# Folds of three layers moved ahead of the steady slots, and three output turns moved from TensorE to DMA

**Profile.** One profiled execution on the slowest core, in us unless ns is written; L12 is line 12 of the kernel. 1 busy time (PEld: TensorE's weight loads), 2 busy tenths in 40 slices (PEclk: granted clock), 3 DMA queues, 4 the chain that ended last, 5 costly groups with the idle time before them and its releaser, 6 DMA issues.

```text
span 382.7 us, 6888 instructions
## 1 busy us (share of the span) xinstructions
PE 359.8 (94%) x2147; PEld 184.2 (48%) x2147; DVE 335.1 (88%) x653; ACT 295.3 (77%) x502; POOL 255.5 (67%) x276
## 2 busy tenths in 40 slices
PE   1999999999999999999999999999999999999950
PEld 0544555555555555555555555555555555544530
DVE  6989888889889899999988878999997899998885
ACT  3677777777888788889888886878878887777773
POOL 1895555555565567678657585888876666688673
PEclk9999999999999999999999999999999999999985
DMA  8668655445555756776533222475534332244314
GB/s 237 146 110 180 123 118 119 95 110 111 118 131 130 142 119 138 150 152 137 112 66 74 55 56 57 84 137 110 111 83 76 63 57 57 55 84 111 82 29 137
DMA packets 126644, 40.79 MB, mean 107 GB/s; under 512 B 93072, under 2 KB 126480, under 8 KB 126608
## 3 DMA queue, kind: packets, MB, share of 16 engines
q1 hardware_dynamic: 126080, 40.09, 50.4%
q10 hardware_dynamic: 528, 0.26, 0.2%
HBM read 13.34 MB, written 4.19 MB: 46 GB/s over the span
## 4 chain that ended last, share of the span: by engine, by line
PE 87%; DVE 8%; ACT 2%; issue 1%; DMA 1%; DVEq 0%; SPq 0%; ACTq 0%
PE P_r L377 9%; PE P_r L379 9%; PE P_r L378 9%; PE P_z L379 9%; PE P_z L378 9%; PE P_z L377 9%; PE P_agg L394 4%; PE P_agg L392 4%; PE P_hn L377 4%; PE P_in L378 4%; PE P_in L377 4%; PE P_in L379 4%; PE P_hn L379 4%; PE P_hn L378 4%; DMA w_sb<-in_w_T 1%
## 5 line engine op out<-in xcount | busy, mean ns | idle before, releaser
L1003 POOL TENSOR_TENSOR e_sb<-z_sb,hT 128x512 f32<-128x512 f32 x80 | 101.9, 1273 | 95.6 <-ACT z_sb L528 95.4
L1011 POOL TENSOR_TENSOR h_parts<-hT,h_parts 128x512 f16<-128x512 f32 x79 | 93.3, 1181 | 21.1 <-ACT h_parts L558 19.9
L528 ACT ACTIVATE z_sb<-P_z,bias_rz,scale 128x512 f32<-128x512 f32 x80 | 62.2, 778 | 50.7 <-PE P_z L379 50.5
L689 DVE SCALAR_TENSOR_TENSOR t_sb<-P_hn,scale,r_sb 128x512 f32<-128x512 f32 x80 | 59.8, 748 | 29.9 <-ACT r_sb L537 29.5
L542 ACT ACTIVATE P_in<-P_in,columns_sb,scale 128x512 f32<-128x512 f32 x80 | 59.9, 748 | 12.7 <-DVE P_in L695 12.1
L537 ACT ACTIVATE r_sb<-P_r,bias_rz,scale 128x512 f32<-128x512 f32 x80 | 62.3, 779 | 6.7 <-PE P_r L379 4.8
L674 DVE SCALAR_TENSOR_TENSOR P_in<-z_sb,P_in 128x512 f32<-128x512 f32 x80 | 55.3, 691 | 8.9 <-ACT P_in L542 8.3
L681 DVE SCALAR_TENSOR_TENSOR hT<-P_in,scale,e_sb 128x512 f32<-128x512 f32 x80 | 59.3, 741 | 0.1
L695 DVE TENSOR_TENSOR P_in<-P_in,t_sb 128x512 f32<-128x512 f32 x80 | 55.2, 690 | 0.4
L700 DVE TENSOR_TENSOR g_lo<-P_agg,g_hi 128x512 f16<-128x512 f32 x80 | 54.4, 680 | 0.0
L549 ACT CAST g_hi<-P_agg 128x512 f16<-128x512 f32 x80 | 46.3, 579 | 1.7 <-PE P_agg L394 1.7
(11 more groups left out here) (138 smaller groups left out, 730.2 us busy)
## 6 DMA issues: line engine op xcount, KB each, us to landing
adj_sb<-in_adj SPq DMA_DIRECT2D x16, 256.0 KB, 3.5
nodes<-in_x SPq DMA_DIRECT2D x16, 256.0 KB, 3.1
out_h<-nodes SPq DMA_DIRECT2D x15, 256.0 KB, 2.5
hT<-in_xT SPq DMA_DIRECT2D x12, 256.0 KB, 3.3
h_nodes<-h_parts SPq DMA_TRANSPOSE x79, 3.1
raw<-in_xT SPq DMA_DIRECT2D x4, 256.0 KB, 5.4
w_sb<-in_w_T SPq DMA_DIRECT2D x1, 384.0 KB, 4.3
wT_sb<-in_weightT SPq DMA_DIRECT2D x1, 320.0 KB, 4.9
```

The lines of the kernel that those rows point to most:

```text
L528: nc.scalar.activation(z_sb[step % 2][:, :], P_z[:, :], ACT.Sigmoid, bias=column(bias_rz, 1), scale=scale_col(step, OUT)).then_inc(s_zsig, 1)
L689: nc.vector.scalar_tensor_tensor(out=t_sb[step % 2][:, :], in0=P_hn[:, :], scalar=scale_col(step, BHN), in1=r_sb[step % 2][:, :], op0=ALU. ...
L1003: nc.gpsimd.tensor_tensor(e_sb[step % 2][:, :], z_sb[step % 2][:, :], hT[TILE[step]][:, :], ALU.mult).then_inc(s_e, 1)
L1011: nc.gpsimd.tensor_tensor(lo(h_parts[buf(step)]), hT[TILE[step]][:, :], hi(h_parts[buf(step)]), ALU.subtract).then_inc(s_hlo, 1)
```

**Old kernel.**

| | value |
|---|---|
| time, median of 3 runs | 384.07 us (383.62 to 654.67) |
| profiled execution: its own time | 384.5 us |
| span in the profile | 382.7 us |
| PE busy | 359.8 us (94%) |
| DVE busy | 335.1 us (88%) |
| ACT busy | 295.3 us (77%) |
| POOL busy | 255.5 us (67%) |
| POOL busy in the two slices from 334.9 to 354.0 us | 8 tenths |
| mean granted TensorE clock | 0.984 |
| chain that ended last: PE, DVE, ACT | 87%, 8%, 2% |

**Reference program.**

```python
def _gru_cell(m, h, w_ih, w_hh, b_ih, b_hh):
    gi = m @ w_ih.T + b_ih
    gh = h @ w_hh.T + b_hh
    i_r, i_z, i_n = jnp.split(gi, 3, axis=-1)
    h_r, h_z, h_n = jnp.split(gh, 3, axis=-1)
    r = jax.nn.sigmoid(i_r + h_r)
    z = jax.nn.sigmoid(i_z + h_z)
    n = jnp.tanh(i_n + r * h_n)
    return (1.0 - z) * n + z * h
...
    A = (adj != 0).astype(x.dtype)
    h = x
    for l in range(weight.shape[0]):
        m = jnp.einsum('bnd,de->bne', h, weight[l])
        agg = jnp.einsum('bij,bid->bjd', A, m)
        h = _gru_cell(agg, h, w_ih, w_hh, b_ih, b_hh)
    return h * mask[..., None]
...
x = _layernorm(x + _L0_gnn_ref(x, adj, nodemask, ...), axis=-1)   # eps 1e-5
```

**Modification.** The folds of layers 2 and 3 are made in the prologue, in place of two groups of three idle transposes, into the banks P_in[0] and P_z; that of layer 4 is made in slot 1, between its state products and its aggregate products. For layers 1 to 4 ScalarE now writes the scaled fold in float32 to SBUF (`fold_full`), and the banks are free again. The high halves are copied from there on ScalarE (`full_high`), the low halves are made on GpSimd (`full_low`) where VectorE made them. Ranks 8 to 10 are split, turned by DMA transpose and joined like ranks 0 to 7. The batches of the normalization are (0-4), (5-8), (9-10) in place of (0-4), (5-7), (8-10), and the slots of splits, residuals, statistics, chain and normalization are set anew: GpSimd normalizes up to four column blocks in a slot where it was three.

```diff
--- before.py
+++ after.py
@@ -96,44 +96,43 @@
     PRODUCTS = {17: 4, 20: 5, 46: 6, 47: 7}
     START = {16: 5, 17: 6, 19: 7, 21: 8, 22: 9, 23: 10, 42: 11, 43: 12, 44: 13, 45: 14, 46: 15}
     ADJACENCY = {9: 5, 10: 6, 11: 7, 14: 8, 15: 9, 16: 10, 27: 11, 28: 12, 31: 13, 33: 14, 34: 15}
-    FOLD = {6: 2, 8: 3, 10: 4}
-    FOLD_HIGH = {0: 1, 7: 2, 9: 3, 11: 4}
-    FOLD_LOW = {4: 1, 8: 2, 10: 3, 12: 4}
+
+
+    TAKEN = [2, 3, 1, 4]
+    FOLD_HIGH = {2: 1, 7: 2, 9: 3, 11: 4}
+    FOLD_LOW = {3: 1, 8: 2, 10: 3, 12: 4}
 
     RAMP = 5
     RAW = range(1, LANES)
-    IDLE_TURNS = 3
-
-
-
-
-    SPLIT_UP = {24: 0, 27: 1, 30: 2, 33: 3, 36: 4, 51: 5, 54: 6, 57: 7}
-    BY_TRANSFER = 8
-    TURN = {62: 8, 64: 9, 66: 10}
+
+
+
+
+    SPLIT_UP = {24: 0, 27: 1, 30: 2, 33: 3, 36: 4, 50: 5, 53: 6, 56: 7, 59: 8, 62: 9, 65: 10}
+    BY_TRANSFER = 11
     TURN_EARLY = {77: 11, 78: 12, 79: 13}
-    UNSCALE = {63: (8, (0, 1, 2, 3)), 65: (9, (0, 1, 2, 3)), 67: (10, (0, 1, 2, 3))}
+    UNSCALE = {}
     for _slot, _rank in SPLIT_UP.items():
         UNSCALE[_slot + 4] = (_rank, (0, 1))
         UNSCALE[_slot + 5] = (_rank, (2, 3))
     UNSCALE_LATE = {77: 11, 78: 12, 79: 13}
-    RESIDUAL = {30: 0, 33: 1, 36: 2, 39: 3, 42: 4, 57: 5, 60: 6, 63: 7, 64: 8, 66: 9, 68: 10, 78: 11, 79: 12, 80: 13}
-    STATS = {31: 0, 34: 1, 37: 2, 40: 3, 43: 4, 58: 5, 61: 6, 64: 7, 65: 8, 67: 9, 69: 10}
-
-
-    NORM_BATCHES = [(0, 5), (5, 8), (8, 11), (11, 14), (14, 16)]
+    RESIDUAL = {_slot + 6: _rank for _slot, _rank in SPLIT_UP.items()} | {78: 11, 79: 12, 80: 13}
+    STATS = {_slot + 7: _rank for _slot, _rank in SPLIT_UP.items()}
+
+
+    NORM_BATCHES = [(0, 5), (5, 9), (9, 11), (11, 14), (14, 16)]
     NORM_BATCH_OF = [b for b, (r0, r1) in enumerate(NORM_BATCHES) for _ in range(r0, r1)]
     CHAIN = {44: (0, (), (0, 1), ()), 45: (0, (), (2, 3), ()), 46: (0, (), (4, 5), ()), 47: (0, (), (6, 7), ()),
              48: (0, (), (8, 9), ()), 49: (0, (), (10, 11), ()),
-             65: (1, (), (0, 1), ()), 66: (1, (), (2, 3), ()), 67: (1, (), (4, 5), ()), 68: (1, (), (6, 7), ()),
-             69: (1, (), (8, 9), ()), 70: (1, (), (10, 11), ()),
-             71: (2, (0,), (1,), (2,)), 72: (2, (3,), (4,), (5,)), 73: (2, (6,), (7,), (8,)), 74: (2, (9,), (10,), (11,))}
+             67: (1, (), (0, 1), ()), 68: (1, (), (2, 3), ()), 69: (1, (), (4, 5), ()), 70: (1, (), (6, 7), ()),
+             71: (1, (), (8, 9), ()), 72: (1, (), (10, 11), ()),
+             73: (2, (0,), (1,), (2,)), 74: (2, (3,), (4,), (5,)), 75: (2, (6,), (7,), (8,)), 76: (2, (9,), (10,), (11,))}
     CHAIN_STAGES = 12
 
     ROOTED = len(NORM_BATCHES) - 2
     ROOTED_STAGES = 8
     NORMALIZE = {}
-    _counts = {50: 3, 51: 3, 52: 3, 53: 1, 54: 3, 55: 1, 56: 3, 57: 1, 58: 2,
-               71: 3, 72: 3, 73: 3, 74: 3, 75: 3, 76: 3, 77: 3, 78: 2, 79: 1}
+    _counts = {50: 3, 51: 4, 52: 1, 53: 3, 54: 4, 55: 1, 56: 1, 57: 3, 73: 4, 74: 4, 75: 4, 76: 4, 77: 4, 78: 2, 79: 2}
     _next = 0
     for _slot, _count in _counts.items():
         NORMALIZE[_slot] = range(_next, _next + _count)
@@ -173,6 +172,7 @@
         whh_lo = sb("whh_lo", [128, GATES * C], fp16)
         u_hi = [sb(f"u_hi{l}", [128, GATES * C], fp16) for l in range(LAYERS)]
         u_lo = [sb(f"u_lo{l}", [128, GATES * C], fp16) for l in range(LAYERS)]
+        u_full = {l: sb(f"u_full{l}", [128, GATES * C]) for l in TAKEN}
         ident = sb("ident", [128, 128])
         ident_bf = sb("ident_bf", [128, 128], bf16)
         col_no = sb("col_no", [128, 32])
@@ -246,6 +246,7 @@
         s_fold, s_wpeak, s_wpeaks, s_wchain, s_omega = sem("s_fold"), sem("s_wpeak"), sem("s_wpeaks"), sem("s_wchain"), sem("s_omega")
         s_whh_hi, s_whh_lo, s_uhi, s_ulo, s_wcols = sem("s_whh_hi"), sem("s_whh_lo"), sem("s_uhi"), sem("s_ulo"), sem("s_wcols")
 
+        s_taken = sem("s_taken")
         s_hn, s_r, s_in, s_z, s_agg = sem("s_hn"), sem("s_r"), sem("s_in"), sem("s_z"), sem("s_agg")
         s_rsig, s_zsig, s_ntanh, s_ghi, s_hhi = sem("s_rsig"), sem("s_zsig"), sem("s_ntanh"), sem("s_ghi"), sem("s_hhi")
         s_t, s_u, s_v, s_h, s_glo = sem("s_t"), sem("s_u"), sem("s_v"), sem("s_h"), sem("s_glo")
@@ -437,6 +438,8 @@
                 def z_state():
                     if s >= 1:
                         pe.wait_ge(s_zsig, done(s - 1))
+                    else:
+                        pe.wait_ge(s_taken, TAKEN.index(3) + 1)
                     three_pass(P_z, gate(whh_hi, GZ), gate(whh_lo, GZ), *h, True, False)
 
                 def r_aggregate():
@@ -446,6 +449,8 @@
                     three_pass(P_r, gate(u_hi[l], GR), gate(u_lo[l], GR), *g, False, True).then_inc(s_r, 1)
 
                 def n_aggregate():
+                    if s == 0:
+                        pe.wait_ge(s_taken, TAKEN.index(2) + 1)
                     if s == 1:
                         pe.wait_ge(s_peaks, 4)
                     if s >= 2:
@@ -464,6 +469,9 @@
                         aggregate(s)
                     n_state()
                     z_state()
+                    if s == 1:
+                        pe.wait_ge(s_taken, TAKEN.index(1) + 1)
+                        fold(P_T, 4)
                     r_aggregate()
                     if s == RAMP - 1:
                         aggregate(s + 1)
@@ -479,17 +487,12 @@
                     z_state()
                     n_aggregate()
                     z_aggregate()
-                if s in FOLD:
-                    pe.wait_ge(s_ulo, FOLD[s])
-                    fold(P_T, FOLD[s])
                 if s in SPREAD:
                     if SPREAD[s] == 4:
-                        pe.wait_ge(s_ulo, LAYERS)
+                        pe.wait_ge(s_taken, len(TAKEN))
                     else:
                         pe.wait_ge(s_peaks, SPREAD[s])
                     spread(P_T, SPREAD[s])
-                if s in TURN:
-                    turn(TURN[s])
 
             pe.wait_ge(s_eye_bf, 1)
             spread(P_hn, 0)
@@ -503,13 +506,11 @@
             spread(P_z, 1)
             fold(P_in[1], 0)
             fold(P_T, 1)
-
-            for _ in range(IDLE_TURNS):
-                nc.tensor.transpose(graph(P_T, 3), ident[:, :], ident[:, :])
+            fold(P_in[0], 2)
             aggregate(0)
             spread(P_agg[1], 2)
-            for _ in range(IDLE_TURNS):
-                nc.tensor.transpose(graph(P_T, 3), ident[:, :], ident[:, :])
+            pe.wait_ge(s_peaks, 2)
+            fold(P_z, 3)
             pe.wait_ge(s_whh_lo, 1)
             pe.wait_ge(s_wpeaks, 1)
             pe.wait_ge(s_peaks, 2)
@@ -573,6 +574,14 @@
             def fold_high(bank, l):
                 act.wait_ge(s_fold, l + 1)
                 nc.scalar.activation(u_hi[l][:, :], bank[:, 0:GATES * C], ACT.Copy, scale=omega_u[:, :]).then_inc(s_uhi, 1)
+
+            def fold_full(bank, l):
+                act.wait_ge(s_fold, l + 1)
+                nc.scalar.activation(u_full[l][:, :], bank[:, 0:GATES * C], ACT.Copy, scale=omega_u[:, :]).then_inc(s_taken, 1)
+
+            def full_high(l):
+                act.wait_ge(s_taken, TAKEN.index(l) + 1)
+                nc.scalar.copy(u_hi[l][:, :], u_full[l][:, :]).then_inc(s_uhi, 1)
 
             def split_up(rank):
                 act.wait_ge(s_h, done(FINAL[RANKED[rank]]))
@@ -615,7 +624,9 @@
             nc.scalar.activation(whh_hi[:, :], whh_sb, ACT.Copy, scale=omega[:, :]).then_inc(s_whh_hi, 1)
             fold_high(P_in[1], 0)
             raw_high(1)
+            fold_full(P_in[0], 2)
             aggregate_high(0)
+            fold_full(P_z, 3)
             raw_high(2)
             act.wait_ge(s_bias, 1)
             for s in range(STEPS):
@@ -633,8 +644,12 @@
                     state_high(5)
                 if RAMP - 1 <= s < STEPS - 1:
                     aggregate_high(s + 1)
+                if s == 0:
+                    fold_full(P_T, 1)
+                if s == 1:
+                    fold_full(P_T, 4)
                 if s in FOLD_HIGH:
-                    fold_high(P_T, FOLD_HIGH[s])
+                    full_high(FOLD_HIGH[s])
                 if s in START:
                     scaled_start(START[s])
                 if s in SPLIT_UP:
@@ -932,8 +947,6 @@
                     minus_change(s - 1)
                 if 1 <= s < LANES - 1:
                     adjacency(s + 1)
-                if s in FOLD_LOW:
-                    fold_low(P_T, FOLD_LOW[s])
                 if s in PEAKS:
                     peaks_of(P_T, PEAKS[s])
                 if s in STATS:
@@ -1027,6 +1040,11 @@
                                                   scale[:, t, INV:INV + 1], None, ALU.mult)
                 ins.then_inc(s_scale, 1)
 
+            def full_low(l):
+                pool.wait_ge(s_uhi, l + 1)
+                pool.wait_ge(s_ulo, l)
+                nc.gpsimd.tensor_tensor(u_lo[l][:, :], u_full[l][:, :], u_hi[l][:, :], ALU.subtract).then_inc(s_ulo, 1)
+
             def join_up(rank):
                 pool.wait_ge(s_half[rank % 2], 16 * (rank // 2 + 1))
```

(2 more changed lines are left out.)

**Forecast.** TensorE was taken to bound the kernel from prologue to last slot. A gross gain of 3.2 us (folds 1.9, turns 1.3) less about 0.7 us gave net 2.5 us: 381.6 us, range 380.4 to 383.6 us.

**Effect.** Run time stayed within half a per cent, up by 0.44%.

The changed kernel takes 385.85 us (median of 12 runs, 384.88 to 387.03) against 384.07 us: a ratio of 1.0044, 95% interval 1.0033 to 1.0056, so 0.4% slower. Two of the twelve runs of the kernel before took 437.09 and 654.67 us and are left out of the ratio. The profiled execution took 384.92 us, the fastest but one of its twelve, with a span of 383.1 us; its granted clock over the span is 0.987 against 0.984.

What follows compares the result with a forecast made beforehand.

Steps and rivals of the forecast that it cites:

- what leaves TensorE: In the steady slots, work taken off TensorE comes off the end time; gross gain 3.2 us.
- three folds: Two matmuls each, leaving TensorE's steady slots: 0.64 us a fold, 1.9 us for all.
- three turns: Slots with a turn take 4.77 us, the next without one 4.33 us: 0.44 us each, 1.3 us for all.
- what is added to the other engines is free while they keep up: In the steady slots, extra work on engines other than TensorE costs nothing as long as they keep up.
- The named way to the other side: Slots 73 to 79: GpSimd falls behind, z*h comes late, TensorE waits several tenths a slot; ends at 385.5 us.
- the added splits and joins are harmless: VectorE loses three fold halves and gets three splits and joins, as slots 24 to 59 already carry.
- a later slot 0: Folds of layers 2 and 3 in the prologue make slot 0 begin 0.2 to 0.5 us later.
- the fold of layer 4 in slot 1: It lies in the 0.46 us wait for g_lo in slot 1 and adds 0.2 us.
- the whole loss there: Prologue and slots 0 and 1, with ScalarE's extra copies perhaps delaying g_lo: about 0.7 us given back.

Runs made afterwards that it cites:

- the folds alone with moved stages: Kernel before with only the layer 1 to 4 folds changed, and stages 1, 4, 7, 10 of the second chain batch issued earlier: 383.69 us, ratio 0.9982.

**Why the prediction was wrong.**

**Main cause of the measured outcome.** The changed kernel is 0.4% slower (385.85 against 384.07 us) because VectorE's and ScalarE's queues were stopped at a few places of the new plan by 1.0 to 2.3 us each, and TensorE waited: 2.97 us in slots 72 to 77, where small chain instructions on VectorE stood for up to 1.19 us until a long GpSimd instruction ended, and 1.26 us in slots 51 and 52, where ScalarE stood for a state that it was sent to copy one slot too early. With the split one slot later, three intermediates of the chain in PSUM and four of its stages moved ahead, and the folds and transfers kept, the kernel took 382.65 us, 0.9950 of the kernel before (0.9931 to 0.9969). Slots 51, 52, 72 and 73, which held 3.1 us of the loss, were then as long as in the kernel before; 1.1 us in slots 74 to 77 stayed, and for these the cause is read from the trace and not shown by a run.

**Right: what leaves TensorE.** The prediction took 0.64 us for each of three folds and 0.44 us for each of three turns off the end, 3.2 us in all. The slots that held them shrank by 1.94 and 1.31 us.

**Wrong: "what is added to the other engines is free while they keep up".** This is the step that failed: the prediction put at nothing what cost 4.2 us in slots 51, 52 and 72 to 77. It compared busy times with the length of a slot and left out the order of work inside the slot. VectorE was 88% busy before and after, and still the trace has instructions of 8 to 16 columns that take 1.0 to 1.2 us instead of 0.17 us. Each has two inputs in SBUF (or is the one tensor_scalar of the chain, from SBUF to SBUF) and ends 0.02 to 0.03 us after the GpSimd instruction that it overlaps. The Trainium skill, on the page "SBUF — State Buffer", says in the section "Who interferes with whom" that a VectorE instruction with two SBUF inputs contends with a GpSimd instruction that reads SBUF, and in the section "SBUF: two separate sides" that whichever starts first has the shared ports for the whole instruction while the other blocks. The trace agrees, with 1.19 us for one that started 0.11 us into a GpSimd instruction of 1.27 us. With two intermediates of the chain (newton and the late half) in PSUM, the same instruction at the same place took 0.18 us, slot 72 fell from 5.23 to 4.33 us and the kernel to 384.09 us.

**Why only now.** Such collisions were in the kernel before as well (one of 1.17 us in slot 71, and 1.16 us in each of slots 72 to 74), but at the end of VectorE's round, where they cost TensorE at most 0.2 us a slot (slots 73 to 75 lasted 4.37, 4.52 and 4.53 us). The chain instructions between VectorE's low half and the candidate just missed GpSimd, by 0.19 us in slot 72. The change moved the residual of rank 10 from slot 68 to slot 71 and the chain of the second batch two slots on; the residual held the first chain instruction of slot 72 to 329.96 us, and the second then fell under GpSimd's z times h, in front of the candidate. This is read from the trace; no run moved the residual or the chain back alone. With the folds alone, and that plan untouched, 0.36 us of lag on VectorE were enough for the same: slot 72 lasted 5.25 us and the kernel 384.22 us, ratio 0.9995. What caused that lag is open, though it stands at the same instruction of both kernels with the folds alone.

**The named way to the other side had the size and not the mechanism.** The prediction named one way to a slower kernel: GpSimd falls behind under four normalizations a slot, and it ends at 385.5 us. That this lies near the measured 385.85 us is luck. The chain that ended last does run through GpSimd in slots 73 to 77, its normalizations included. But GpSimd was busy 4.13 of 4.52 us in slot 75 and again in slot 76, as estimated (4.1 us with four), while VectorE was busy for all of the 4.52 us. With those normalizations cut to 16 of 128 columns (0.4 us less work a slot, the rest left unnormalized) slots 76 and 77 kept their length and the kernel did not get faster but took 386.65 us: a GpSimd that is done earlier put z times h 0.06 us ahead of another small instruction, which took 1.23 us instead of 0.15 us. And slot 72, which has no normalization, stalls by 0.90 us.

**The split that came too early.** That the added splits and joins are harmless, since slots 24 to 59 already carry such, was said of VectorE's busy time and left out that ScalarE splits too and that rank 5 changed its slot. Its split moved from slot 51 to slot 50, while the state that it copies is written only at the end of VectorE's work of slot 50; ScalarE stood 2.27 us for it. With the split put back (and the counts of normalizations of slots 52 and 53 swapped), slot 51 went from 5.47 to 4.33 us and the kernel took 385.35 us; its join then shared slot 53 with the next rank's split, the two copies took 1.40 and 1.29 us, and slot 55 took 0.35 us back.

**The start.** The prediction gave 0.2 to 0.5 us for a later slot 0, 0.2 us for the fold of layer 4 in slot 1 and about 0.7 us for the whole loss there. From TensorE's first matmul on w_peak to slot 0 it was 5.38 us in the profile before, and 5.62 to 6.79 us (mean 6.15 us) in the seven profiles of kernels with the new folds, so 0.2 to 1.4 us later and 0.77 us on average, while slot 1 cost nothing (5.30 against 5.32 us). The parts were mis-sized, their sum was not. The fold of layer 2 as the changed kernel's profile and that of the folds alone with moved stages have it:

```profile
10.68 1.00 PE L421 MATMUL P_in<-w_sb,wT_sb 128*128 128x384 f32 x2
```

```profile
11.24 1.49 PE L423 MATMUL P_in<-w_sb,wT_sb 128*128 128x384 f32 x2
```

In the first the matmuls sped up midway; in the second the fold ran at the slower pace throughout, as the two folds ahead of it did in all profiles (1.28 us from the start of a fold to that of the next against 0.65 us for a fold in slot 6 of the kernel before, a factor of two as between 1.2 and 2.4 GHz; the profile's granted clock reads 1.00 there, so the pace is read from the starts alone). The profiled execution of the changed kernel was one of the two fortunate ones of seven in this, and its w_sb landed 0.75 us sooner than in the profile before.

**The sum.** From slot 0 to slot 12 -1.97 us, turns -1.31 us, slots 51 and 52 +1.26 us, slots 72 to 77 +2.97 us, start +0.25 us in the profile: +1.20 us, less the 0.75 us by which TensorE began earlier, is +0.45 us, and the spans differ by 0.4 us. With the mean start of the seven profiles, +0.77 us, the sum is +1.72 us; the medians differ by 1.78 us. That last step is an estimate: it rests on a single profile of the kernel before and takes TensorE's first matmul as equally early on average, so part of the agreement may be luck.

**What to carry to other kernels.**

Where TensorE is the bound and another engine is 88% busy, a plan of slots is not checked by adding busy times: look for every instruction ahead of the one that TensorE waits for, at what it waits for and, on VectorE with two SBUF inputs, which GpSimd instruction runs at that moment. A tiny instruction that takes 1 us in place of 0.17 us and ends together with GpSimd's long one was blocked by it here whatever its size, and with one input in PSUM it was freed without being moved. A gain in one stage can shift phases in one far behind it, so compare the traces slot by slot before the cause is put down to the edited lines.

**What was not expected of the hardware.**

A chain instruction of 8 columns took 1.23 us when it began 0.06 us after a GpSimd instruction of 1.26 us, and 0.15 us when it began 0.38 us ahead of it. So with GpSimd's normalizations shorter, 1.36 us in place of 1.79 us for four, the two slots behind them became 1.08 us longer. VectorE's copies of 16-bit halves in the changed kernel took 0.43 us at the shortest and 1.25 us at the median; both kinds of instruction show as busy time, so no list of waits has them.
